# Pairs inside fours: three half-steps in place of four, with factors from shuffled copies of x

## The edit

The six pairs of each four are served by three half-steps x1, x2 and x3 with no zero outputs. An x1/x2 item holds two half-steps of the same two fours, and needs factors in an order that `xt` does not have; they come from `xe`, four tiles filled by six small DMAs from ScalarE's queue, once for each two fours (four times a chunk). An x3 item serves two pairs of fours, with factors from `xt`. A chunk has 62 items, 31 units, in blocks of 16 and 15 units; the dense numbers take the rows of the missing unit. One batch of sums in each chunk has three units, the others two. `product` has 8 slots (9 before), `x_hi` and `x_lo` 4 (3 before), and the places of the fours in the list are shifted.

```diff
+XE = 4
...
-    a, b = 2 * q, 2 * q + 1
-    if q % 2:
-        ITEMS.append((("own", b - 2, None), ("own", b, None)))
-        ITEMS.append((("row", b - 2, a - 2), ("row", b, a)))
-    ITEMS += [(("row", a, k), ("row", b, k)) for k in range(a)]
+    a, b, p = 2 * q, 2 * q + 1, q // 2
+    rows = [(("row", a, k), ("row", b, k)) for k in range(a)]
+    inner = [(("x1", p, None), ("x2", p, None))] if q % 2 else []
+    if q % 4 == 3:
+        ITEMS.append((("x3", p - 1, None), ("x3", p, None)))
+    at = a // 2 if q == FOURS - 1 else a
+    ITEMS += rows[:at] + inner + rows[at:]
...
-PRODUCT_SLOTS = 9
-X_SLOTS = 3
+PRODUCT_SLOTS = 8
+X_SLOTS = 4
...
-SUM_EVERY, SUM_AT = 4, 2
+BATCHES = [range(u, u + 2) for u in range(0, UNITS_PER_BLOCK, 2)]
+BATCHES += [range(16, 19)] + [range(u, u + 2) for u in range(19, UNITS, 2)]
...
-FOUR_AT = (-10, -6, -2, 2, 10, 18, 30, 42)
-FIRST_FOUR_AT = (-1, -1, 3, 7, 14, 18, 30, 42)
+FOUR_AT = (-10, -6, -2, 2, 10, 18, 26, 34)
+FIRST_FOUR_AT = (-1, -1, 2, 6, 14, 18, 28, 40)
+XE_AT = (-4, 8, 20, 42)
+FIRST_XE_AT = (-1, 8, 20, 42)
...
-PIECE_ITEMS = (48, 51, 54, 57, 60)
+PIECE_ITEMS = (47, 50, 53, 56, 59)
...
+            def fill_xe(c, p):
+                a, b = 4 * p, 4 * p + 2
+                act.wait_ge(hi_made, c * FOURS + 2 * p + 2)
+                if c or p:
+                    act.wait_ge(products_done, (c * N_ITEMS if p else (c - 1) * N_ITEMS) + inner_item((p - 1) % 4) + 1)
+                low, high = slice(0, D), slice(D, P)
+                act.dma_start(xe[low, 0, :], xt[high, b, :]).then_inc(xe_made, 16)
+                act.dma_start(xe[low, 2, :], xt[low, b, :]).then_inc(xe_made, 16)
+                act.dma_start(xe[high, 0::2, :], xt[high, b + 1:b + 2, :].broadcast_to([D, 2, CHUNK])).then_inc(xe_made, 16)
+                act.dma_start(xe[low, 1::2, :], xt[low, a + 1:a + 2, :].broadcast_to([D, 2, CHUNK])).then_inc(xe_made, 16)
+                act.dma_start(xe[high, 1, :], xt[low, a, :]).then_inc(xe_made, 16)
+                act.dma_start(xe[high, 3, :], xt[high, a, :]).then_inc(xe_made, 16)
...
             def multiply(g):
...
-                x = factor(g % N_ITEMS)
...
+                if kind == "row":
+                    t = t.rearrange("p a s n -> p (a s) n")
+                    x = xt[:, k:k + 1, :].broadcast_to([P, 4, CHUNK])
+                else:
                     out = out.rearrange("p (a s) n -> p a s n", a=2)
+                    if kind == "x1":
+                        dve.wait_ge(xe_made, 96 * (c * 4 + m + 1))
+                        x = xe[:].rearrange("p (s a) n -> p a s n", a=2)
+                    else:
+                        x = xt[:, 4 * m:4 * m + 8, :].rearrange("p (s a o) n -> p a s o n", a=2, o=2)[:, :, :, 1, :]
```

More of the change, by code:

```diff
@@ L45 @@
 UNITS = N_ITEMS // 2
-BLOCKS = 4 * UNITS * 2 // P
-UNITS_PER_BLOCK = UNITS // BLOCKS
-ITEMS_PER_BLOCK = 2 * UNITS_PER_BLOCK
+UNITS_PER_BLOCK = 16
+BLOCKS = -(-UNITS // UNITS_PER_BLOCK)
 def contracted(step):
     kind, m, _ = step
-    return (m, m) if kind == "row" else (m - 1, m)
+    return {"row": (m, m), "x1": (4 * m + 2, 4 * m), "x2": (4 * m + 3, 4 * m + 1), "x3": (4 * m, 4 * m + 2)}[kind]
 def factors(step):
     kind, m, k = step
-    return (k, k) if kind == "row" else (m - 1, m)
+    e, o = 8 * m, 8 * m + 4
+    return {"row": ((2 * (k or 0), 2 * (k or 0) + 1),) * 2,
+            "x1": ((o + 1, o + 3), (e + 2, e)),
+            "x2": ((o, o + 3), (e + 2, e + 1)),
+            "x3": ((e + 2, e + 3), (o + 2, o + 3))}[kind]
 def last_contraction(q):
@@ L66, in last_factor, with inner_item @@
 def last_factor(q):
-    return max(j for j, item in enumerate(ITEMS) for step in item for m in factors(step) if m // 2 == q)
+    return max(j for j, item in enumerate(ITEMS) for step in item for pair in factors(step) for f in pair if f // 4 == q)
+def inner_item(p):
+    return ITEMS.index((("x1", p, None), ("x2", p, None)))
 def z_place(j, half, group, h):
@@ L74, in z_place @@
             32 * (2 * (j % 2) + group) + 2 * (unit % UNITS_PER_BLOCK) + h)
-DENSE_ROWS = [z_place(j, half, g, 1 - h) for j, item in enumerate(ITEMS) for half, (kind, _, _) in enumerate(item)
-              if kind == "own" for g, h in ((0, 1), (1, 0))]
+Z_ROWS = 2 * BLOCKS
+DENSE_ROWS = [z_place(j, half, g, h) for j in range(N_ITEMS, 2 * UNITS_PER_BLOCK * BLOCKS)
+              for half in range(2) for g in range(2) for h in range(2)]
 assert len(DENSE_ROWS) == DENSE
[L81 to L87, removed]
+K_PARTS = -(-N_ITEMS // 4)
+K_STEPS = 16
+K_TENSORS = -(-NS // K_STEPS)
 LANDING = 4
 T_SLOTS = 3
-PRODUCT_SLOTS = 9
-X_SLOTS = 3
-SUM_EVERY, SUM_AT = 4, 2
-FOUR_AT = (-10, -6, -2, 2, 10, 18, 30, 42)
-FIRST_FOUR_AT = (-1, -1, 3, 7, 14, 18, 30, 42)
+PRODUCT_SLOTS = 8
[6 more added lines that the diff above has]
+FIRST_XE_AT = (-1, 8, 20, 42)
 K_FIRST = 5
@@ L110, in lo_behind, with placed, xe_at, block_of @@
     return 0 if c == 0 and q < 5 else 2
-PIECE_ITEMS = (48, 51, 54, 57, 60)
+PIECE_ITEMS = (47, 50, 53, 56, 59)
+def placed(table, first_table, g):
+    return [(c, q) for c in range(CHUNKS) for q in range(len(table))
+            if g == c * N_ITEMS + table[q] and c or g == first_table[q] and not c]
 def fours_at(g):
-    return [(c, q) for c in range(CHUNKS) for q in range(FOURS)
-            if g == c * N_ITEMS + FOUR_AT[q] and c or g == FIRST_FOUR_AT[q] and not c]
+    return placed(FOUR_AT, FIRST_FOUR_AT, g)
+def xe_at(g):
+    return placed(XE_AT, FIRST_XE_AT, g)
 def units_at(g):
-    if g % SUM_EVERY != SUM_AT:
-        return ()
-    return [u for u in ((g - 6) // 2, (g - 4) // 2) if u >= 0]
-def block_at(g):
-    n, rest = divmod(g - SUM_AT, ITEMS_PER_BLOCK)
-    return n - 1 if rest == 0 and n > 0 else None
+    return [c * UNITS + u for c in range(CHUNKS) for batch in BATCHES if g == c * N_ITEMS + 2 * batch[-1] + 4
+            for u in batch]
+def block_of(u):
+    c, n = divmod(u, UNITS)
+    return c * BLOCKS + n // UNITS_PER_BLOCK
+def place_in_block(u):
+    return u % UNITS % UNITS_PER_BLOCK
+def block_at(g):
+    units = units_at(g)
+    return block_of(units[-1]) if units and block_of(units[-1]) != block_of(units[-1] + 1) else None
+def last_unit(n):
+    c, b = divmod(n, BLOCKS)
+    return c * UNITS + min((b + 1) * UNITS_PER_BLOCK, UNITS) - 1
 def build(nc, ids, dense_t, tables, kern, w1, b1, w2, b2, w3, out):
@@ L156, in build @@
         for n in range(K_TENSORS):
-            k_hi.append(sb(f"k_hi{n}", [P, K_STEPS, P], F32R, pair_phase))
+            steps = min(K_STEPS, NS - n * K_STEPS)
+            k_hi.append(sb(f"k_hi{n}", [P, steps, P], F32R, pair_phase))
             k_phase = ExitStack()
-            k_raw.append(sb(f"k_raw{n}", [P, K_STEPS, P], F32, k_phase))
+            k_raw.append(sb(f"k_raw{n}", [P, steps, P], F32, k_phase))
             k_phase.close()
-            k_lo.append(sb(f"k_lo{n}", [P, K_STEPS, P], F32R, pair_phase))
+            k_lo.append(sb(f"k_lo{n}", [P, steps, P], F32R, pair_phase))
         xt = sb("xt", [P, M, CHUNK], F32, pair_phase)
+        xe = sb("xe", [P, XE, CHUNK], F32, pair_phase)
         x_hi = sb("x_hi", [P, X_SLOTS, 2, CHUNK], F32R, pair_phase)
@@ L199, in build @@
         lo_made = sem("lo_made")
+        xe_made = sem("xe_made")
         t_done = sem("t_done")
@@ L233, in k_part @@
         def k_part(tensors, n):
-            return tensors[8 * n // K_STEPS][:, 8 * n % K_STEPS:8 * n % K_STEPS + 8, :]
+            first = 8 * n % K_STEPS
+            return tensors[8 * n // K_STEPS][:, first:first + min(8, NS - 8 * n), :]
         def z_bank():
@@ L249, in load_k @@
                 sp.dma_start(k_part(k_raw, n),
-                             kern[n].rearrange("p (s o) -> p s o", o=P)).then_inc(k_loaded[n], 16)
+                             kern[n, :, :min(8, NS - 8 * n), :]).then_inc(k_loaded[n], 16)
             def finish_block(c, b):
@@ L348, in sum_unit @@
             def sum_unit(u):
-                r = u % UNITS_PER_BLOCK
+                r = place_in_block(u)
                 pe.wait_ge(products_done, 2 * u + 2)
                 if r == 0 and u:
-                    pe.wait_ge(z_copied, u // UNITS_PER_BLOCK)
+                    pe.wait_ge(z_copied, block_of(u))
                 for i in range(4):
@@ L356, in sum_unit @@
                                      product[:, g % PRODUCT_SLOTS, 2 * group:2 * group + 2, :].rearrange("p s n -> p (s n)"),
-                                     start=(r == 0), stop=(r == UNITS_PER_BLOCK - 1), skip_group_check=True)
+                                     start=(r == 0), stop=(u == last_unit(block_of(u))), skip_group_check=True)
                 last.then_inc(summed, 1)
@@ L367, in _ @@
                     transpose_four(c, q)
-            for u in range(units_at(TOTAL - SUM_EVERY + SUM_AT)[-1] + 1, TOTAL // 2):
+            for u in range(max(u for g in range(TOTAL) for u in units_at(g)) + 1, CHUNKS * UNITS):
                 sum_unit(u)
@@ L431, in take_four @@
```

(40 more changed lines are left out.)

## The computation

```python
e = jnp.stack([tbl_0[ids[:, 0]], ..., tbl_31[ids[:, 31]]], axis=1)      # 2048 x 32 x 64
row, col = np.triu_indices(32, k=1)                                     # 496 pairs
z = jnp.einsum('bni,oni,bno->bn', e[:, row], L0_rec_kernel, e[:, col])
h = jnp.concatenate([z, dense_ctx], axis=1)                             # 512 wide
h = jnp.maximum(h @ W_top1 + b_top1, 0.0)
h = jnp.maximum(h @ W_top2 + b_top2, 0.0)
return h @ W_top3
```

## The kernel as it stood

| | |
|---|---|
| time, median of 3 runs | 809.45 us (808.52 to 810.7) |
| the profiled execution: time, span | 810.58 us, 808.8 us |
| TensorE (PE) busy | 763.0 us, 94% |
| VectorE (DVE) busy | 669.5 us, 83% |
| GpSimd (POOL) busy | 498.4 us, 62% |
| ScalarE (ACT) busy | 133.1 us, 16% |
| DMA, HBM read and written | 31.33 and 4.33 MB |
| chain that ended last | PE 90%, POOL 3%, DVE 2% |

### One profiled run, no edit

The page is one execution under the profiler, slowest core; times in us unless marked ns, Lnnn a source line. Parts: engine busy times, 40 slices in busy tenths (PEclk is TensorE's granted clock), DMA queues, the critical chain, the costliest instruction groups (busy, mean ns, idle before and its releaser), DMA issues.

```text
span 808.8 us, 19726 instructions
## 1 busy us (share of the span) xinstructions
PE 763.0 (94%) x8752; PEld 520.7 (64%) x8752; DVE 669.5 (83%) x620; ACT 133.1 (16%) x209; POOL 498.4 (62%) x518
## 2 busy tenths in 40 slices
PE   0279999999999999999999999999999999998998
PEld 0256666666667666666666667666666666666885
DVE  3678989899998989989989898999989999896321
ACT  4321011100111011011110111001110110123542
POOL 7777777777777777775777577776777573000000
PEclk9979999999999999999999999999999999999999
DMA  7621111111111111111111111111111110061000
GB/s 238 204 52 29 41 27 40 29 41 28 28 43 27 40 28 41 27 43 21 41 28 40 21 40 28 41 29 22 41 28 41 22 41 15 20 231 38 29 0 1
DMA packets 30861, 36.83 MB, mean 46 GB/s; under 512 B 13364, under 2 KB 17972, under 8 KB 30776
## 3 DMA queue, kind: packets, MB, share of 16 engines
q0 software_dynamic: 16384, 16.81, 9.9%
q1 hardware_dynamic: 14392, 18.76, 7.2%
HBM read 31.33 MB, written 4.33 MB: 44 GB/s over the span
## 4 chain that ended last, share of the span: by engine, by line
PE 90%; POOL 3%; DVE 2%; issue 2%; DMA 1%; ACT 1%; DVEq 0%
PE t_ps L344 49%; PE z_ps L355 28%; PE x_ps L326 5%; POOL landing L309 3%; PE t_ps L381 2%; PE t_ps L383 2%; PE t_ps L382 2%; DVE product L530 2%; PE t_ps L397 1%; PE t_ps L395 1%; PE t_ps L396 1%; DMA landing<-tbl,ids_sb 0%; PE z_ps L410 0%; DMA ids_sb<-ids 0%; ACT xt L426 0%
## 5 line engine op out<-in xcount | busy, mean ns | idle before, releaser
L530 DVE TENSOR_TENSOR product<-t_ps,xt 128x1024 f32<-128x1024 f32 x512 | 592.9, 1217 | 60.9 <-PE t_ps L344 59.9
L309 POOL DMA_INDIRECT landing<-tbl,ids_sb x512 | 497.7, 972 | 176.5 <-issue 154.5
L344 PE MATMUL t_ps<-x_hi,k_hi 64*128 64x256 f32 x2048 | 318.2, 307 | 8.2 <-DVE x_lo L507 7.1
L344 PE MATMUL t_ps<-x_hi,k_lo 64*128 64x256 f32 x2048 | 291.1, 280 | 0.0
L344 PE MATMUL t_ps<-x_lo,k_hi 64*128 64x256 f32 x2048 | 290.6, 280 | 0.0
L344 PEld LDWEIGHTS t_ps<-x_hi,k_hi 64*128 64x128 f32 x2048 | 195.9, 187 | 90.6 <-issue 45.5
L355 PE MATMUL z_ps<-product,selector 128*32 128x512 f32 x2048 | 247.5, 600 | 2.1 <-DVE product L530 2.1
L344 PEld LDWEIGHTS t_ps<-x_hi,k_lo 64*128 64x128 f32 x2048 | 196.8, 188 | 0.0
L344 PEld LDWEIGHTS t_ps<-x_lo,k_hi 64*128 64x128 f32 x2048 | 196.6, 188 | 0.0
L426 ACT ACTIVATE xt<-x_ps 128x512 f32<-128x512 f32 x64 | 38.3, 599 | 564.3 <-PE x_ps L326 544.0
L355 PEld LDWEIGHTS z_ps<-product,selector 128*32 128x32 f32 x2048 | 53.6, 109 | 97.0 <-DVE product L530 40.1
(11 more groups left out here) (29 smaller groups left out, 147.0 us busy)
## 6 DMA issues: line engine op xcount, KB each, us to landing
k_raw<-kern SPq DMA_DIRECT2D x16, 512.0 KB, 4.2
landing<-tbl,ids_sb POOLq DMA_INDIRECT x512
z_scratch<-z_stage SPq DMA_DIRECT2D x16, 256.0 KB
z_raw<-z_scratch SPq DMA_DIRECT2D x4, 1024.0 KB, 10.3
z_scratch<-dense_t SPq DMA_DIRECT2D x64, 2.0 KB
w_raw<-w SPq DMA_DIRECT2D x1, 1024.0 KB, 5.6
w_raw<-w SPq DMA_DIRECT2D x1, 512.0 KB, 6.5
ids_sb<-ids SPq DMA_DIRECT2D x1, 224.0 KB, 5.1
```

Source lines behind the costliest of these rows:

```text
L309: pool.indirect_dma_start(out=landing[:, n % LANDING, t, a, :], out_offset=None, in_=tables[f][:, :], in_offset=bass.IndirectOffsetOnAxis( ...
L344: last = pe.matmul(t_ps[:, g % T_SLOTS, group, half, :], k[(2 * j + half) // K_STEPS][rows, (2 * j + half) % K_STEPS, :], x[rows, (c * FOU ...
L530: dve.tensor_tensor(out, t, x, op=ALU.mult).then_inc(products_done, 1)
```

## Expected

TensorE was taken as the bound: 2.56 us less a chunk, 20.5 us in eight, minus 1.3 us in the first chunk and 3 us for the three-unit sums, left about 16 us, so 793 us, range 788.5 to 799.

## Timing with the edit

The edit saved 1.2% of the run time.

The changed kernel takes 800.88 us (median of 4 runs, 799.83 to 801.67), the kernel before in the same comparison 809.32 us (808.52 to 810.7). The ratio is 0.9883, with a 95% interval of 0.9864 to 0.9902. It is faster, by 8.4 us; 16 were forecast. The two profiled executions, 810.58 and 800.42 us, stand 10.2 us apart, as do their spans, 808.8 and 798.6 us.

The account below looks back on a forecast made before the run.

Parts of the forecast that it names:

- The gain of two items: On TensorE, taken as the bound: two of 64 items fewer save 2.56 us a chunk, 20.5 us in eight.
- The price of the three-unit batch: Once per chunk six items run in a row with three result slots; VectorE falls behind: about 0.4 us, 3 us in all.
- The first chunk: At the start, paced by gathers, one removed item lies ahead of the fourth four, where TensorE only waits longer: minus 1.3 us.
- The forecast's 81 us: VectorE's work per chunk after the change: 62 x 1.22 + 8 x 0.68, some 81 us, against TensorE's 83.5.
- The gathers and the fills: Gathers, 81.5 us a chunk, are the nearest limit, with 2 us of slack; the fills of the copies should be hidden.
- The strongest way to slower: 24 fills a chunk stretch twelve gathers: 88.8 us a chunk, kernel near 829 us; slower in all given 0.05.

## Review

### Why the prediction was wrong

The forecast was 793 us (788.5 to 799), and 800.88 were measured. The direction was right and half of the gain was missing. The main cause is one batch of sums in each chunk that has three units: with it taken apart and nothing else changed, the kernel took 792.81 us in place of 801.32.

In what follows, an item is one piece of TensorE's list, 0.82 us of contraction there and one product on VectorE; two items are a unit, which TensorE sums once both products are made; a four is a group of four fields that is gathered, transposed and split together.

**The gain of two items: right.** TensorE was taken to be the bound, and two items less to be worth 2.56 us a chunk. In the changed kernel with its three-unit sum taken apart (two units after item 38, the third after item 40), the period from chunk to chunk is 83.5 us against 86.0 before: 2.5 us.

**The price of the three-unit batch: this is the step that failed.** It was put at "about 0.4 us, 3 us in all". Measured, it is 1.1 to 1.2 us a chunk: the changed kernel took 801.32 us, and with the batch taken apart alone 792.81 us, which is 8.5 us. In that comparison the kernel before took 811.16 us, so 9.8 of about 16 us had arrived; of the other 6 the batch is 5.5 (8.5 in place of 3), and the rest is about the 0.9 that the first chunk lost beyond its forecast (below). The mechanism was the one forecast (six items contracted in a row, three result slots, VectorE slower for an item than TensorE), but the sum left out a term. The change moves a chunk's last four from item 42 to item 34, so its split, 0.68 us on VectorE, comes behind item 36, in the middle of the run of items 35 to 40. With the split alone moved out of the run, behind item 42, the kernel took 797.69 us, and a chunk 0.54 us less. The other 0.56 us are the slots, which had been put at 0.4. The first chunk shows the slots alone without an experiment, since its last four stands at item 40: its six items took 5.47 us (94.64 to 100.11 us in the chain of waits), 0.57 us over the 4.9 of an ordinary run.

The arithmetic that would have found it goes by the two engines' order. TensorE asks for six results' room in 4.9 us; VectorE has six products and a split to do, 7.5 us in its timeline (434.11 to 441.59 us), and can lag behind only by the slots. With three slots the sixth item cannot start before the third product has ended, which was 5.05 us into the run (433.16 to 438.21 us), where five items take 4.1. Over a whole chunk VectorE had time enough: it was busy for 76.0 us of the 84.6. The forecast's 81 us for it were too many, as they added up single products of 1.22 us, and products in a row overlap (four took 4.61 us). What mattered was its order within some six microseconds.

Faster products could have absorbed it, but no run here tries any. By the Trainium skill, "VectorE: DVE Perf Modes", section "Why PSUM operands drop a tier", an fp32 operation with an operand in PSUM runs in the basic mode; its table in the section on the TRN2 errata gives an estimate of (120 + 1024) / 0.96 = 1192 ns, and the trace agrees to 2% with 1216 ns. By the Trainium skill, "PSUM — Partial Sum Buffer", section "Specifications (TRN2)", there are 8 banks of 2 KiB per partition; the three slots of `t_ps` (12 KiB), `x_ps` and `z_ps` fill them, so there is no room for a fourth slot; no run here shows that.

**The first chunk: a loss forecast, too small.** It was put at 1.3 us, for a removed item at a place where TensorE only waits longer for a gather. That part was seen as forecast. The item lies ahead of the third four, where TensorE's last wait for a gather ended at 41.35 us (40.55 before). The fourth four was taken at 52.38 us (52.28 before), and the fifth, behind the same item 14, at 66.03 us (64.74 before), as eight items lie between and not seven. The forecast did not see that the first item that needs the fifth four moves from 16 to 15. Before, TensorE contracted item 15 while the fifth four was copied and split, and then three items to the next sums (2.41 us); after, it waits through that time and then has four to do (3.27 us). That is another 0.86 us. With the batch's 0.57 us these make 2.7 us, so the first chunk ends at the same time as before.

**The gathers and the fills: right.** The gathers, at 81.5 us a chunk, were seen as the nearest limit, with 2 us of slack. They did not become one: the list of GpSimd's waits still has it stopped by full landing slots, 13.9 us in the changed kernel (20.6 before), and TensorE waits for a landing three times, all at the start, as before. The strongest way to slower, gathers stretched by the traffic of the fills (the small DMAs that copy tiles of `xt` into `xe`), did not come: a gather took 969 ns on average, against 972 before. With the fills left out (the products that read the copies then take other tiles) the kernel took 799.87 us with an unchanged period of 84.6 us. Products waited once for a fill, 4.3 us in the first chunk.

### What to carry to other kernels

When work is taken out of a list in which one engine's bursts are matched to another's pace, count the longest run between two breathing spaces, with everything that the slower engine does in that run, and not only its own item; the average over a chunk hides it. An odd remainder is better given a place of its own than added to a batch: here the batch of three cost 8.5 us, 3.6 of them for the split that fell into its run, and the same sums in batches of two and one left TensorE no wait there. At a start that gathers pace, ask of each removed item whether anything behind it could start earlier.

### What the runs showed of the hardware

A fill takes several microseconds before its copies can be used. The timeline of ScalarE's queue in the changed kernel, for the first fill (start us, us):

```profile
31.82 0.52 ACTq L481 DMA_DIRECT2D xe<-xt  x1
...
32.37 0.61 ACTq L482 DMA_DIRECT2D xe<-xt  x1
33.01 0.65 ACTq L483 DMA_DIRECT2D xe<-xt  x1
33.69 0.63 ACTq L484 DMA_DIRECT2D xe<-xt  x1
34.35 0.63 ACTq L485 DMA_DIRECT2D xe<-xt  x1
35.01 0.64 ACTq L486 DMA_DIRECT2D xe<-xt  x1
```

Issuing six small transfers took 3.8 us of ScalarE's queue, and the product that waited for them started at 41.29 us, 9.5 us after the first issue and 5.6 us after the last had been issued; the kernel loads were still under way then. In steady state no product waited for a fill; the shortest time from the first issue to the product that reads the copies is 9.4 us (126.06 to 135.51 us in chunk 1).

The granted clock at the start differs from one execution to another. After a stretch in which TensorE was busy for 5.2 of 20 us, the changed kernel's profile has half clock (1.2 GHz) from 40 us (0.50 on average to 45 us) and 0.53 on average between 45 and 50 us, and that of the kernel with the three-unit batch taken apart has full clock (2.4 GHz) in the same ten microseconds after a stretch just as idle (5.3 of 20 us). The kernel before had half clock there too (0.50 and 0.51). It is worth little here: the four items ahead of the fourth four took 5.40 us in the chain with half clock and 5.03 us with full clock.
